# The eight maxima of a context tile written to a PSUM column instead of an SBUF tile

### What is the reference?

```python
xq = quant_dequant_act_1x128(layernorm(x))      # one scale per row and block of 128
wq = quant_dequant_weight_128x128(ctx_2048)     # one scale per block of 128 x 128:
#   amax = max(|block|);  safe = max(amax, 1e-6)
#   q = (block * (448 / safe)).astype(float8_e4m3fn);  result q * (safe / 448)
x = x + einsum('emk,enk->emn', xq, wq)
x = x + moe_forward(layernorm(x), router, experts, shared)   # top 8 of 32 experts
```

### Which lines change?

The reduction writes its eight maxima to one column of PSUM bank 1 (partitions 0 to 7, column 256) in place of the SBUF tile `amax_k`, and the copy that spreads them reads them there. The copy's destination `amax_b` stays in SBUF. The order of instructions and the semaphores stay as they are.

```diff
-        amax_k = sb("amax_k", [KB, 1])
...
         small = bank[1]
...
+        max_k = small[0:KB, 2 * P:2 * P + 1]
...
             def context_max_all(c):
                 v.wait_ge(s_cm1, c + 1)
-                link(v.tensor_reduce(amax_k[:], small[0:KB, 0:P], AX_X, ALU.max))
+                link(v.tensor_reduce(max_k, small[0:KB, 0:P], AX_X, ALU.max))
                 after(v, s_cm2, c)
-                v.tensor_copy(amax_b[:], amax_k[:].to_broadcast([KB, P])).then_inc(s_cred, 1)
+                v.tensor_copy(amax_b[:], max_k.to_broadcast([KB, P])).then_inc(s_cred, 1)
```

### What does the profiler show before the change?

One profiled execution on the slowest core, in us unless ns is written; L12 is line 12 of the kernel. 1 busy time (PEld: TensorE's weight loads), 2 busy tenths in 40 slices (PEclk: granted clock), 3 DMA queues, 4 the chain that ended last, 5 costly groups with the idle time before them and its releaser, 6 DMA issues.

```text
span 6336.3 us, 95699 instructions
## 1 busy us (share of the span) xinstructions
PE 6167.7 (97%) x28267; PEld 5099.6 (80%) x28269; DVE 2399.5 (38%) x3562; ACT 1988.2 (31%) x3511; POOL 2982.4 (47%) x2744
## 2 busy tenths in 40 slices
PE   4998899999999999999999999999999999999998
PEld 3877778888878888888888888888888888888887
DVE  8995545322233322333333333333343333343231
ACT  6774212222222222232222222222233333243221
POOL 6663001656144454544445454444545444454544
PEclk9999999999999999999999999999999999999999
DMA  3444422432255535565555555555566656576333
GB/s 106 159 150 137 113 63 57 103 65 62 62 102 103 101 66 100 106 141 104 103 101 106 100 106 101 104 102 101 106 140 118 128 115 131 101 161 124 66 61 60
DMA packets 309154, 654.98 MB, mean 103 GB/s; under 512 B 86814, under 2 KB 119584, under 8 KB 309088
## 3 DMA queue, kind: packets, MB, share of 16 engines
q0 software_dynamic: 155296, 322.67, 30.1%
q1 hardware_dynamic: 153792, 331.53, 19.9%
HBM read 441.39 MB, written 210.34 MB: 103 GB/s over the span
## 4 chain that ended last, share of the span: by engine, by line
PE 89%; DVE 5%; issue 3%; DMA 2%; ACT 1%; POOL 0%; SPq 0%; DVEq 0%; POOLq 0%; ACTq 0%
PE bank L1188 29%; PE bank L1190 29%; PE bank L1189 29%; PE bank L1327 2%; DVE amax_b L798 1%; DMA idx_g<-slots 1%; DVE w_lo L787 0%; DVE bank L843 0%; PE bank L1183 0%; DVE row_out L872 0%; DVE scr L772 0%; DMA scr<-tokens 0%; DMA tokens<-scr 0%; POOL scr L437 0%; DVE w_raw L772 0%
## 5 line engine op out<-in xcount | busy, mean ns | idle before, releaser
L1190 PE MATMUL bank<-w_hi,xT_lo 128*128 128x512 f32 x5856 | 2290.4, 391 | 0.0
L1188 PE MATMUL bank<-w_hi,xT_hi 128*128 128x512 f32 x5600 | 2222.8, 397 | 16.3 <-issue 10.0
L1189 PE MATMUL bank<-w_lo,xT_hi 128*128 128x512 f32 x5600 | 2185.2, 390 | 0.0
L437 POOL DMA_INDIRECT scr<-tokens,idx_q x1088 | 1077.5, 990 | 482.3 <-issue 242.9
L1190 PEld LDWEIGHTS bank<-w_hi,xT_lo 128*128 128x128 f32 x5856 | 1103.6, 188 | 237.4
L1188 PEld LDWEIGHTS bank<-w_hi,xT_hi 128*128 128x128 f32 x5600 | 1055.8, 189 | 227.5 <-issue 20.3
L1189 PEld LDWEIGHTS bank<-w_lo,xT_hi 128*128 128x128 f32 x5600 | 1057.1, 189 | 210.1
L461 POOL DMA_INDIRECT out_dram<-row_out,idx_s x270 | 466.2, 1726 | 1534.8 <-ACT row_out L697 1524.9
L1188 PE MATMUL bank<-w_hi,hT 128*128 128x512 f32 x2928 | 1144.5, 391 | 11.4 <-issue 6.0
L1189 PE MATMUL bank<-w_lo,hT 128*128 128x512 f32 x2928 | 1141.2, 390 | 0.0
L955 DVE TENSOR_TENSOR silu<-bank,silu 128x512 f32<-128x512 f32 x334 | 230.5, 690 | 2167.7 <-PE bank L1190 2159.0
(11 more groups left out here) (195 smaller groups left out, 3982.8 us busy)
## 6 DMA issues: line engine op xcount, KB each, us to landing
w_raw<-in_L_ffn_w_gate_dram SPq DMA_DIRECT2D x128, 512.0 KB, 8.7
w_raw<-in_L_ffn_w_up_dram SPq DMA_DIRECT2D x128, 512.0 KB, 16.5
w_raw<-in_L_ffn_w_down_dram SPq DMA_DIRECT2D x32, 2048.0 KB, 7.9
scr<-tokens SPq DMA_DIRECT2D x64, 512.0 KB
out_dram<-row_out POOLq DMA_DIRECT2D x64, 512.0 KB, 14.1
scr<-tokens,idx_q POOLq DMA_INDIRECT x1088, 2.9
scr<-in_x_dram SPq DMA_DIRECT2D x32, 512.0 KB, 5.9
out_dram<-row_out SPq DMA_DIRECT2D x32, 512.0 KB, 8.2
```

The source lines that it names most:

```text
L437: pool.indirect_dma_start(out=row_in[:, r * QH:(r + 1) * QH], out_offset=None, in_=token_quarters, in_offset=bass.IndirectOffsetOnAxis(ap= ...
L1188: pe.matmul(dst, xs[0], ws[0], start=first, stop=False)
L1189: pe.matmul(dst, xs[0], ws[1], start=False, stop=False)
L1190: return pe.matmul(dst, xs[1], ws[0], start=False, stop=last)
```

### How long did it take before?

| what | before |
|---|---|
| median of three runs | 6335.95 us |
| the profiled execution, its own time | 6337.84 us |
| its span in the trace | 6336.3 us |
| PE busy over the span | 6167.7 us (97%) |
| DVE busy over the span | 2399.5 us (38%) |
| POOL busy over the span | 2982.4 us (47%) |
| DVE amax_b L798 in the chain that ended last | 1% of the span |
| 60 to 100 us: PE, DVE, POOL busy of 40.00 us | 9.32, 38.55, 27.87 us |
| 150 to 200 us: PE, DVE, POOL busy of 50.00 us | 49.40, 48.46, 35.24 us |
| one step, 301.81 to 318.45 us: PE, DVE, POOL busy of 16.64 us | 16.62, 16.13, 11.35 us |

### What was expected?

It took VectorE, then GpSimd's passes, then from 120 us an almost full TensorE to bound the first phase; gains of 10, 3 and 12 us sum to 25 us (0.4%), giving 6311 us, range 6294 to 6325 us.

### What happened to the run time?

New time over old: 0.9954, so close to no change.

After the change the kernel takes 6307.96 us (median of six runs, 6304.38 to 6317.45); beside it the kernel before took 6337.17 us. The ratio is 0.9954, 95% interval 0.9944 to 0.9965: 29 us less, 0.46%.

A forecast was written before the change was run, and what follows sets the result against it.

The forecast's parts named there:

- A copy from SBUF to SBUF waits while GpSimd holds SBUF: First phase, copy spreading eight maxima: 2.28 to 2.35 us instead of 0.21, ending with the GpSimd addition beside it.
- Reading PSUM, the copy escapes although its output goes to SBUF, at about 0.22 us: Spreading copy, every step: about 0.22 us, freeing 2.1 us of VectorE for each of 30 held copies, 63 us in all.
- The strongest way to no gain: Copy held whatever it reads, as its output goes to SBUF: copy stays 2.35 us, time about 6336 us.
- Five early steps bound by VectorE give 2.1 us each, 10 us in all: Early first phase, steps of 7.5 us bound by VectorE: five copies should give 2.1 us each, 10 us.
- The next four steps give 3 us, since GpSimd's passes nearly fill them: Next four steps: GpSimd's five passes and the rounding between take about 14 us a round; gain perhaps 3 us.
- From 120 us on TensorE limits the gain to 0.5 us in each of 23 steps, 12 us in all: From 120 us, TensorE almost full: its step 16.03 us against VectorE's 16.64, so some 0.5 us for 23 steps, 12 us.
- If the wait moves to the rounding steps, part of the gain is lost: Rounding steps, which read and write SBUF: if the wait only moves there, part of the gain is lost; no size given.
- The second phase shifts unchanged: Routing and expert phase, after the first phase ending about 475 us: it shifts unchanged.

### Why was the prediction right, and where its terms were off?

The main cause: the copy that spreads the eight maxima was held for about 2.1 us in 30 of 32 steps by the GpSimd instruction that ran beside it. Reading its source from PSUM it is not held, takes 0.28 us instead of 2.35, and VectorE's steps shorten by as much as the other engines allow. The measured gain is 29 us (6337.17 to 6307.96); 25 us were forecast (6311 us).

- *A copy from SBUF to SBUF waits while GpSimd holds SBUF.* Borne out. With the maxima left in SBUF and a reduction in place of the copy, the spreading took 0.27 us in every step and the kernel 6306.1 us. With the same copy moved to a moment at which GpSimd was idle, which worked in 25 of the 30 steps, it took 0.21 us there and the kernel 6319.08 us. The Trainium skill, "SBUF — State Buffer", section "Who interferes with whom", has this rule: copies and tensor-scalar operations can enter modes that use the port pair shared with GpSimd, whoever comes second blocks fully, and on Trainium2 reductions never contend. These traces agree: 2.35 us for the held copy, 0.27 us for the reduction.
- *Reading PSUM, the copy escapes although its output goes to SBUF, at about 0.22 us.* Borne out as a mechanism; it took 0.28 us. The strongest way to no gain, a copy held whatever it reads, is out. The Trainium skill, "VectorE: DVE Perf Modes", section "What auto-detection actually checks", says that 2×_2P, a mode of that kind, is taken only with the source and the destination in SBUF; the trace agrees so far as the copy from PSUM took 0.28 us and the free one from SBUF 0.21 us.
- *Five early steps bound by VectorE give 2.1 us each, 10 us in all.* This step failed: they gave 7.3 us. The last two gave 2.0 us each, but the first three only 1.1 us each, since they were not bound by VectorE alone. A loop through the single buffer of the rounding step (VectorE writes it, GpSimd adds and subtracts it, VectorE may write again) takes 6.37 us a round, and the step could fall from 7.5 us only to that, with VectorE then idle for 2.26 us.
- *The next four steps give 3 us, since GpSimd's passes nearly fill them.* Borne out: 2.5 us; three of them now take 13.8 to 14.0 us.
- *From 120 us on TensorE limits the gain to 0.5 us in each of 23 steps, 12 us in all.* This term was too small: the last 20 steps, from 134 us on, gave 19.6 us, about 1 us each. (The count was also too high: with the five and the four before them it makes 32 steps, and only 30 copies were held.) The limit itself was right for the steps that also transpose context tiles, but it was read too high. TensorE's step of 16.03 us in the trace of before counts as busy for 16.02 us, yet after the change a step with as many matmuls (93) took 15.77 us: a full busy bar was not TensorE's shortest period. So these steps lost 0.86 us (16.64 to 15.78). The nine steps without that transposing, 15.35 to 15.46 us before, were not held at that length by TensorE: five fell to 14.0 us, GpSimd's round, and four to 14.9 to 15.4 us. Two long steps at the changes of batch fell from 22.8 to 20.05 us.
- *If the wait moves to the rounding steps, part of the gain is lost.* It did in the steps that GpSimd bounds: a scaling that takes 0.68 us where nothing holds it took 1.42 us until GpSimd's multiplication ended.
- *The second phase shifts unchanged.* Borne out: 5863.9 us from the last copy to the end before, 5866.0 us after, and 5861.0 to 5866.0 us in the four kernels of the experiments.

The two misses, 3 us too much in the early steps and 8 us too little in the late ones, partly cancelled, so that a sum within 4 us of the measured gain is in part luck. The 30 held copies gave back about 62 us of VectorE's time, and only part of that reached the end. Putting VectorE work back behind the copy bears this out: 2.00 us a step took 24.5 us of the gain away (6332.5 us), 0.93 us a step 4 us, which is within the spread of the runs (6312.1 us).

### What carries over to other kernels?

A small instruction of VectorE with a duration far above that of its first execution may be waiting inside its bar (here 2.3 us against 0.21); look at what GpSimd has in work at its start and whether both end together. Such a copy can be freed by a source in PSUM, by an instruction that isn't held (a reduction over an axis of one), or by a place ahead of what releases GpSimd, where that release isn't what sets the step. Price the gain by the period to which the step can fall, loops through single buffers included, and read an engine's own period with its waits taken out.

### What did the runs show of the hardware?

A copy of only 8 partitions and 128 elements was held for the rest of a GpSimd instruction of 2.4 us just as a 128 x 1024 scaling was (1.42 us instead of 0.68). All 30 held copies ended 0.07 to 0.09 us behind the GpSimd instruction beside them: the price is what is left of GpSimd's instruction, not the copy's size. And the detour costs almost nothing: 0.27 us for the reduction from SBUF and 0.28 us for the copy from PSUM, against 0.21 us for the free copy.
